# The edge loop's segment maximum taken one pass, its sums and merged rows two passes behind the sorting

### What is the reference?

```python
x_cat = jnp.concatenate([node_feat[src], node_feat[dst], edge_feat], axis=-1)
r = x_cat @ Wr.T + br
q = (node_feat @ Wq.T + bq).reshape(n, H, D)      # n = 1250, H = 8, D = 64
k = (r @ Wk.T + bk).reshape(e, H, D)              # e = 20000
v = (r @ Wv.T + bv).reshape(e, H, D)
a = jnp.einsum('ehd,ehd->eh', q[dst], k) * scaler
amax = jax.ops.segment_max(a, dst, num_segments=n)
ae = jnp.exp(a - amax[dst])
asum = jax.ops.segment_sum(ae, dst, num_segments=n)
attn = ae / asum[dst]
m = v * attn[..., None]
out = jax.ops.segment_sum(m, dst, num_segments=n).reshape(n, H * D)
```

### What was edited?

The loops of every engine run for one pass more. TensorE's order in pass p becomes keys of p, turned runs of p - 1, sums of p - 2, first values of p, spread maximum of p - 1, second values of p, sorting of p. VectorE adds v of p - 1 and makes the low part of the weighed rows of p - 2, makes the one-hots of p - 1, scans p - 1, forms the scores of p, and then merges p - 2 and takes the maximum of p - 1. ScalarE weighs the second tile of p - 2 first, and the first tile of p - 1 right after the exponential. GpSimd fetches old rows one pass later and stores two passes behind. Two waits are added on TensorE for the bank that sorting and denominators share. The products are no longer split to take the small ones in.

```diff
@@ -1111,14 +1111,15 @@
 
             fetch_kv(0)
             fetch_q(0)
-            for p in range(PAIRS + 1):
+            for p in range(PAIRS + 2):
+                if p + 1 < PAIRS:
+                    fetch_q(p + 1)
+                if 1 <= p <= PAIRS:
+                    fetch_old(p - 1)
                 if p + 1 < PAIRS:
                     fetch_kv(p + 1)
-                    fetch_q(p + 1)
-                if p < PAIRS:
-                    fetch_old(p)
-                if p >= 1:
-                    store(p - 1)
+                if p >= 2:
+                    store(p - 2)
             pool.wait_ge(put[PAIRS % 2], landed(PAIRS - 2))
             pool.wait_ge(put[(PAIRS - 1) % 2], landed(PAIRS - 1))
 
@@ -1146,20 +1147,19 @@
                     act.wait_ge(den_scaled, p - 1)
                 act.activation(expd[p % 2][:, 0:n, :, :], diff[p % 2][:, 0:n, :, :], ACT.Exp, scale=SCALE).then_inc(exp_ready, 1)
 
-            def weigh_v(p):
+            def weigh_v(t):
+                p, u = t // 2, t % 2
                 act.wait_ge(exp_ready, p + 1)
-                for u in range(tiles_of(p)):
-                    t = 2 * p + u
-                    act.wait_ge(v_added, t + 1)
-                    if p >= 1:
-                        act.wait_ge(wv_lo_ready, t - 1)
-                    for h in range(H):
-                        act.activation(wv[:, u, h * DH:(h + 1) * DH], vv[:, u, h * DH:(h + 1) * DH], ACT.Copy,
-                                       scale=expd[p % 2][:, u, 0, h:h + 1]).then_inc(wv_ready, 1)
-                    act.wait_ge(wv_ready, H * (t + 1))
-                    if p >= 1:
-                        act.wait_ge(summed, t - 1)
-                    act.activation(wv_hi[:, u, :], wv[:, u, :], ACT.Copy).then_inc(wv_hi_ready, 1)
+                act.wait_ge(v_added, t + 1)
+                if p >= 1:
+                    act.wait_ge(wv_lo_ready, t - 1)
+                for h in range(H):
+                    act.activation(wv[:, u, h * DH:(h + 1) * DH], vv[:, u, h * DH:(h + 1) * DH], ACT.Copy,
+                                   scale=expd[p % 2][:, u, 0, h:h + 1]).then_inc(wv_ready, 1)
+                act.wait_ge(wv_ready, H * (t + 1))
+                if p >= 1:
+                    act.wait_ge(summed, t - 1)
+                act.activation(wv_hi[:, u, :], wv[:, u, :], ACT.Copy).then_inc(wv_hi_ready, 1)
 
             def scale_old(p):
                 for u in range(tiles_of(p)):
@@ -1169,16 +1169,17 @@
                         act.activation(rows, rows, ACT.Copy, scale=expd[p % 2][:, u, 1, h:h + 1]).then_inc(old_scaled, 1)
 
             high_part(0)
-            for p in range(PAIRS + 1):
-                if p >= 1:
-                    weigh_v(p - 1)
+            for p in range(PAIRS + 2):
+                if p >= 2 and tiles_of(p - 2) == 2:
+                    weigh_v(2 * p - 3)
                 if p + 1 < PAIRS:
                     high_part(p + 1)
-                if p >= 1:
-                    scale_old(p - 1)
-                if p < PAIRS:
-                    copy_runs(p)
-                    weights(p)
+                if p >= 2:
+                    scale_old(p - 2)
+                if 1 <= p <= PAIRS:
+                    copy_runs(p - 1)
+                    weights(p - 1)
+                    weigh_v(2 * p - 2)
 
         @block.vector
         def _(dve):
@@ -1190,21 +1191,24 @@
                 dve.tensor_tensor(efT_lo[b][:, 0:n, :, :], efT[b][:, 0:n, :, :], efT_hi[b][:, 0:n, :, :].bitcast(F32),
                                   ALU.subtract).then_inc(lo_ready, 1)
 
-            def one_hots(p):
-                b, n = p % 2, tiles_of(p)
+            def rank_one_hots(p):
+                n = tiles_of(p)
                 if p >= 1:
                     dve.wait_ge(sorted_done, 2 * p)
                 dve.tensor_tensor(to_rank[:, 0:n, :], iota_row[:, :].unsqueeze(1).to_broadcast([P, n, P]),
                                   bc(rank[:, 2 * p:2 * p + n], P), ALU.is_equal).then_inc(onehots, 1)
+
+            def row_one_hots(p):
+                b, n = p % 2, tiles_of(p)
                 dve.wait_ge(row_in[b], 32 * (p // 2 + 1))
+                if p >= 1:
+                    dve.wait_ge(top_done, 2 * p)
+                dve.tensor_scalar(from_end[:, 0:n, :], end_line[b][:, 0:n * P].rearrange("p (u e) -> p u e", e=P),
+                                  iota_col[:, 0:1], None, ALU.is_equal).then_inc(onehots, 1)
                 if p >= 2:
                     dve.wait_ge(summed, 2 * (p - 1))
                 dve.tensor_tensor(same[b][:, 0:n, :], dst_line[b][:, 0:n * P].rearrange("p (u e) -> p u e", e=P),
                                   bc(dst_f[:, 2 * p:2 * p + n], P), ALU.is_equal).then_inc(onehots, 1)
-                if p >= 1:
-                    dve.wait_ge(top_done, 2 * p)
-                dve.tensor_scalar(from_end[:, 0:n, :], end_line[b][:, 0:n * P].rearrange("p (u e) -> p u e", e=P),
-                                  iota_col[:, 0:1], None, ALU.is_equal).then_inc(onehots, 1)
 
             def add_k(t):
                 p, u = t // 2, t % 2
@@ -1293,71 +1297,59 @@
             dve.memset(kk[:, :, :, DH:HW], 1.0).then_inc(ones_placed, 1)
             dve.wait_ge(ones_placed, 1)
             low_part(0)
-            for p in range(PAIRS + 1):
-                here, both = p < PAIRS, p < PAIRS and tiles_of(p) == 2
-                if p >= 1 and tiles_of(p - 1) == 2:
+            for p in range(PAIRS + 2):
+                here, last, older = p < PAIRS, 1 <= p <= PAIRS, p >= 2
+                if last:
+                    add_v(2 * p - 2)
+                if older:
+                    wv_low_part(2 * p - 4)
+                if last:
+                    row_one_hots(p - 1)
+                if last and tiles_of(p - 1) == 2:
                     add_v(2 * p - 1)
+                if older and tiles_of(p - 2) == 2:
+                    wv_low_part(2 * p - 3)
+                if last:
+                    scan(p - 1)
                 if here:
-                    one_hots(p)
-                if p >= 1:
-                    wv_low_part(2 * p - 2)
-                if here:
-                    add_k(2 * p)
-                    times_q(2 * p)
-                    sum_scores(2 * p)
-                if p >= 1 and tiles_of(p - 1) == 2:
-                    wv_low_part(2 * p - 1)
-                if both:
-                    add_k(2 * p + 1)
-                    times_q(2 * p + 1)
-                    sum_scores(2 * p + 1)
+                    for t in range(2 * p, 2 * p + tiles_of(p)):
+                        add_k(t)
+                        times_q(t)
+                        sum_scores(t)
+                    rank_one_hots(p)
                 if p + 1 < PAIRS:
                     low_part(p + 1)
-                if p >= 1:
-                    scale_den(p - 1)
-                if both:
-                    add_v(2 * p)
-                if here:
-                    scan(p)
-                if p >= 1:
-                    merge_rows(p - 1)
-                if here:
-                    maximum(p)
-                if here and not both:
-                    add_v(2 * p)
+                if older:
+                    scale_den(p - 2)
+                    merge_rows(p - 2)
+                if last:
+                    maximum(p - 1)
             for c in range(C):
                 dve.tensor_tensor(xnT[:, c, :], xT_hi[:, c, :].bitcast(F32), xT_lo[:, c, :].bitcast(F32), ALU.add)
 
         @block.tensor
         def _(pe):
-            def product(out, t, col, half_way, near_end):
+            def product(out, t, col):
                 b, u = t // 2 % 2, t % 2
                 for c in range(C):
-                    if c == 3:
-                        half_way()
                     pe.matmul(out[:, :], efT_hi[b][:, u, c, :], Me_hi[:, c, col:col + D], start=c == 0, stop=False)
                     pe.matmul(out[:, :], efT_hi[b][:, u, c, :], Me_lo[:, c, col:col + D], start=False, stop=False)
                 pe.wait_ge(lo_ready, t // 2 + 1)
                 for c in range(C):
-                    if c == 2:
-                        near_end()
                     last = pe.matmul(out[:, :], efT_lo[b][:, u, c, :], Me_hi[:, c, col:col + D],
                                      start=False, stop=c == C - 1)
                 return last
 
-            def nothing():
-                return None
-
             def keys(t):
                 pe.wait_ge(hi_ready, t // 2 + 1)
                 if t >= 2:
                     pe.wait_ge(k_added, t - 1)
-                product(psK[t % 2], t, 0, nothing, nothing).then_inc(k_done, 1)
-
-            def values(t, half_way, near_end):
+                product(psK[t % 2], t, 0).then_inc(k_done, 1)
+
+            def values(t):
                 if t >= 2:
                     pe.wait_ge(v_added, t - 1)
-                product(psV[t % 2], t, D, half_way, near_end).then_inc(v_done, 1)
```

(28 more changed lines are left out.)

### Where does the old version spend its time?

The page is one execution under the profiler, slowest core; times in us unless marked ns, Lnnn a source line. Parts: engine busy times, 40 slices in busy tenths (PEclk is TensorE's granted clock), DMA queues, the critical chain, the costliest instruction groups (busy, mean ns, idle before and its releaser), DMA issues. The chain is left out here.

```text
span 1841.1 us, 25731 instructions
## 1 busy us (share of the span) xinstructions
PE 1639.0 (89%) x7160; PEld 1193.7 (65%) x7162; DVE 1265.4 (69%) x2943; ACT 1027.1 (56%) x3595; POOL 685.7 (37%) x723
## 2 busy tenths in 40 slices
PE   7989979999999999999999999999994777888523
PEld 6867766777777777777777777777772333444311
DVE  5875726777777777777777777777774455322687
ACT  3882225776777777776777677766773344100011
POOL 0001224555555555555555555555551000000033
PEclk9999989999999999999999999999997888999855
DMA  5664326666666666666666666666653324000001
GB/s 181 205 228 154 123 84 210 210 221 205 193 199 220 211 205 198 221 213 199 201 207 222 209 204 207 217 206 209 202 192 126 134 88 138 0 1 0 23 11 45
DMA packets 129662, 300.20 MB, mean 163 GB/s; under 512 B 29088, under 2 KB 50727, under 8 KB 129522
## 3 DMA queue, kind: packets, MB, share of 16 engines
q0 software_dynamic: 63600, 180.17, 26.9%
q1 hardware_dynamic: 60738, 107.59, 20.7%
q10 hardware_dynamic: 5184, 10.81, 1.5%
HBM read 271.40 MB, written 66.58 MB: 184 GB/s over the span
## 5 line engine op out<-in xcount | busy, mean ns | idle before, releaser
L1157 ACT ACTIVATE wv<-vv,expd 128x64 f32<-128x64 f32 x1256 | 316.3, 334 | 3.2 <-DVE vv L1241 0.6
L1169 ACT ACTIVATE old<-old,expd 128x64 f32<-128x64 f32 x1256 | 307.8, 334 | 0.0
L1107 POOL DMA_INDIRECT merge<-new,put_id x157 | 159.1, 1014 | 364.6 <-DVE new L1291 331.2
L1338 PE MATMUL psV<-M_hi,efT_hi 128*128 128x512 f32 x628 | 266.2, 424 | 0.0
L1338 PE MATMUL psK<-M_hi,efT_hi 128*128 128x512 f32 x628 | 250.2, 398 | 6.3 <-ACT efT_hi L1132 6.3
L1339 PE MATMUL psV<-M_lo,efT_hi 128*128 128x512 f32 x628 | 249.5, 397 | 0.0
L1339 PE MATMUL psK<-M_lo,efT_hi 128*128 128x512 f32 x628 | 248.6, 396 | 0.0
L1344 PE MATMUL psV<-M_hi,efT_lo 128*128 128x512 f32 x628 | 191.5, 406 | 0.0
L1078 POOL DMA_INDIRECT kv<-kv_table,src_id x157 | 155.9, 993 | 88.3 <-issue 46.1
L1248 DVE TENSOR_TENSOR wv_lo<-wv,wv_hi 128x512 fp32r<-128x512 f32 x157 | 107.9, 687 | 104.6 <-ACT wv_hi L1162 104.6
L1344 PE MATMUL psK<-M_hi,efT_lo 128*128 128x512 f32 x628 | 172.1, 395 | 0.0
(11 more groups left out here) (260 smaller groups left out, 3059.3 us busy)
## 6 DMA issues: line engine op xcount, KB each, us to landing
efT<-in_ef_turned_dram SPq DMA_DIRECT2D x78, 512.0 KB, 3.6
merge<-empty ACTq DMA_DIRECT2D x4, 2640.0 KB, 9.7
rows<-merge SPq DMA_DIRECT2D x40, 264.0 KB, 3.7
row_block<-dst_rows POOLq DMA_DIRECT2D x13, 768.0 KB, 5.9
dst_line<-dst_rows SPq DMA_DIRECT2D x78, 128.0 KB, 3.3
end_line<-end_rows SPq DMA_DIRECT2D x78, 128.0 KB, 5.0
kv_table<-kv_out SPq DMA_DIRECT2D x10, 512.0 KB, 3.2
raw<-in_L_gnn_Wr_dram SPq DMA_DIRECT2D x12, 256.0 KB, 5.3
```

The lines of the kernel that those rows point to most:

```text
L1107: pool.indirect_dma_start(out=merge[2 * (p % 2) + u][:, :], out_offset=bass.IndirectOffsetOnAxis(ap=put_id[:, t:t + 1], axis=0), in_=new[p ...
L1157: act.activation(wv[:, u, h * DH:(h + 1) * DH], vv[:, u, h * DH:(h + 1) * DH], ACT.Copy, scale=expd[p % 2][:, u, 0, h:h + 1]).then_inc(wv_ ...
L1169: act.activation(rows, rows, ACT.Copy, scale=expd[p % 2][:, u, 1, h:h + 1]).then_inc(old_scaled, 1)
L1338: pe.matmul(out[:, :], efT_hi[b][:, u, c, :], Me_hi[:, c, col:col + D], start=c == 0, stop=False)
```

### What were the times without the change?

| What | Value |
|---|---|
| median of three runs | 1843.64 us |
| the profiled execution | 1842.98 us, span 1841.1 us |
| TensorE busy | 1639.0 us (89%) |
| VectorE busy | 1265.4 us (69%) |
| ScalarE busy | 1027.1 us (56%) |
| GpSimd busy | 685.7 us (37%) |
| granted TensorE clock in 700 to 1300 us | 1.00 |

### Did it help?

The kernel now needs 0.93% more time.

The changed kernel took 1860.06 us (median of 10 runs, 1855.77 to 1867.04) against 1842.88 us for the kernel before in the same session (1840.42 to 1846.29): a ratio of 1.0093, 95% interval 1.0078 to 1.0108. It is 17.2 us slower, and its runs spread over 11 us, twice as wide as those of the kernel before.

The account below looks back on a forecast made before the run. The prediction took VectorE and ScalarE, waiting for each other, to bound the edge loop at 14.2 us a pass, taken as 14.28. On 1843.64 us, loop +1 and ends +3, plus a little for unseen waits, gave 1849 us, range 1835 to 1866.

Parts of the forecast that it names:

- The step that failed: Edge loop: old rows, gathers, sums and TensorE's work were to fit inside the ring of 14.2 us a pass.
- the ring: Edge loop, VectorE and ScalarE waiting for each other: 11.07 + 2.3 + 0.7 + 0.1 for restarts = 14.2 us a pass.
- TensorE's own work: Edge loop: estimated at 13.9 us a pass from small timeline gaps, so freeing TensorE could bring some 0.35 us a pass.
- the other side named in the forecast: Edge loop: waits overlap other work, TensorE's 13.9 us sets the period, about 1820 us; faster was given 0.20.
- The loop's term: Edge loop: 14.28 us a pass against 14.26, nothing gained, about +1 us in all.
- The ends: Before and after the loop's steady passes: first maximum some 5 us later, last stretch 30 us instead of 32.1, together +3 us.

### Why was the prediction right in direction and small in size?

The forecast was 1849 us with 1835 to 1866 as its range, and slower by over 0.2% at 0.50; the changed kernel took 1860.06 us against 1842.88. Direction and range held, the size did not: 17.2 us instead of about 5, and for a reason that the forecast had ruled out.

**The main cause: the feature load now runs into the old-row gathers.** SyncE issues the next features' load behind its wait for the scan. The change moved the scan, and the 512 KB load with it, from 9 us ahead of the first old-row gather (the next load then came 4.8 us behind it) to 1.7 us behind it in the median. The old rows' landing went from a median of 4.4 to 6.1 us (at most 7.6), and the maximum, which needs them, waited in 28 passes, 15.1 us in all. With the load alone issued early the changed kernel took 1844.68 us, 1.0007 of the kernel before, the landing was 4.4 us again and those waits were 0.6 us. In the other direction, delaying this load in the kernel before, and with it the two 128 KB loads behind it in SyncE's list, made it 1.0142 times as long, 1870.05 us. The step that failed was that old rows and gathers fit inside the ring, the pass of some 14.2 us that VectorE and ScalarE set by waiting for each other: it put their waits at nothing, and did not ask where SyncE's load would go when its wait moved. The measured waits were 15.1 us. The Trainium skill, in DMA: Bandwidth & Descriptors, section Queues, rings and completion order, says that each DMA engine takes its queue rows in turns, packet by packet; by that rule, two transfers on different queues slow each other, and the trace agrees: the load's own landing also went from 3.6 to 6.4 us. How much they slow each other depends on their order in a way that stays open: with the old rows gathered ahead of the q rows (1846.72 us), the load was issued 0.3 us ahead of the first gather in the median from 650 to 865 us, and the old rows landed after 4.1 us; with the scan moved up as well (1838.96 us), it came 1.75 us behind the first gather, and they landed after 6.8 us.

**The ring of VectorE and ScalarE: right.** Forecast were a wait of 2.3 and one of 0.7 us and an undisturbed pass of 14.2 us, since VectorE, done with the maximum, must wait until ScalarE has weighed the rows that it will overwrite. Measured: 2.45, 0.69 and 14.21 us. It also passed each late maximum on to TensorE, whose turning of the runs waited for the scan in 57 passes, by up to 1.7 us: with VectorE's scan moved into the first wait, 1843.24 us were measured although the old rows still landed after 6.5 us, and TensorE's passes stayed at 14.17 to 14.20 us, all but two.

**TensorE's own work, put at 13.9 us a pass: wrong, it is 14.17 to 14.20.** With the feature load issued early and the scan at the start of VectorE's pass, no wait for another engine is left on TensorE, scores are ready 5.6 us before they are sorted, and its pass is 14.17 to 14.20 us, in the order of the change. The kernel before already had 14.17 to 14.19 in all but three passes behind the first. So the small gaps that I took for waits (0.37 us ahead of the sorting) are, as far as these runs show, the cost of going from the products to the small transposes and one-hot products, whatever the order. There was nothing in the steady pass for the change to win; the other side named in the forecast, some 1820 us, was out of reach. What that best kernel did win, 1836.22 us, came from elsewhere: in the profiles, about 6 us in the loop, where the three TensorE passes that were 1.7 to 3.1 us too long are missing, and 4 us behind the 77th maximum, less 4 us at the start.

**The loop's term was mis-sized.** It was put at +1 us (14.28 us a pass against 14.26) and measured +12.9 (14.43); the difference is the waits for the old rows, 15.1 us, of which the average does not show all, because the three long passes of the kernel before, 6.7 us together, were in its 14.26.

**The ends: +3 us forecast.** The first maximum was to come 5 us later and came 5.5 us later, 1.8 of which were there before the loop began. From the 77th maximum to the last merged row I forecast 2 us less and measured 0.4 more (32.8 against 32.4). With the load issued early the same stretch took 31.5 us, and with the scan moved up 28.0, so the order of the last passes allows the 2 us. In the changed kernel the new last passes leave TensorE idle, and its clock falls while it still has a tile of values to make. Busy time by engine with instructions, granted clock, DMA share and GB/s of the changed kernel at its last passes:

```profile
1385.00:1399.00 14.00, 12.46 (x59) 9.24 (x57) 10.70 (x24) 10.16 (x41) 7.03 (x7) 1.00 0.39 115
1399.00:1408.00 9.00, 8.31 (x28) 6.65 (x28) 4.51 (x12) 3.09 (x14) 2.83 (x3) 0.62 0.20 62
1408.00:1426.00 18.00, 5.02 (x15) 3.64 (x15) 6.70 (x20) 14.06 (x54) 2.96 (x3) 0.55 0.06 19
```

The granted clock was 1.00 until 1399, then 0.62: after an idle 2.14 us ahead of 1399.60 the value products follow each other every 0.43 us instead of 0.23, so most of that stretch ran at the lower level, 1.2 GHz. The Trainium skill, in TensorE: Matmul & The Clock Gate, section Part 1: The HAM clock gate, calls the lower level the default and the higher one what activity releases; the trace agrees.

**The three long passes of the kernel before.** Each follows a pause of GpSimd. Its timeline, the second store, the first old-row gather and the maximum of the last of them:

```profile
1188.89 1.00 POOL L1107 DMA_INDIRECT merge<-new,put_id  x1 [2.00 <-issue]
...
1195.74 1.55 POOL L1078 DMA_INDIRECT old<-merge,dst_id  x1 [0.30 <-issue]
...
1203.65 0.17 DVE L1265 TENSOR_TENSOR new<-old,psT 128x16 f32<-128x16 f32 x1 [4.40 <-issue]
```

The same pause stands ahead of 476.43 and 832.79, 356 us from one to the next. The gathers of old rows then came 2.1 us later than in other passes, with the feature load 2.7 us behind the first of them instead of 4.8, and the maximum waited 4.1 to 4.4 us instead of 1.36. The changed kernel pauses in the same way, ahead of 659.77, 1019.35 and 1382.43, and two of its 28 late maxima are behind such a pause. The kernel with the load early and the scan first (1836.22 us) does too, ahead of 652.37, 1007.03 and 1361.70, and has no long pass. What makes GpSimd pause stays open; no run was made for it.

### What carries over to other kernels?

When a change moves the instruction that some DMA queue's list waits for, it moves every transfer behind that wait. List where each load will be issued afterwards and which gathers it will meet, and give them landing times from a stretch where they overlap, not from the old one. A gap ahead of a small product is a wait only if its input arrives at that moment; compare with a pass whose inputs are early before counting it as time to be won. And a ring of two engines that equals the busiest engine's pass leaves no room for any late transfer; here, moving 0.6 us of VectorE's work into the idle part of the ring gave that room back. And a wait that stands in front of one load holds up all that follow in the list: an experiment that delays one load should look where the next ones went.

### What did the runs show of the hardware that I had not expected?

A load of 512 KB issued 1.7 us behind the first of two gathers raised the gathers' median landing by 1.7 us, and its own by 2.8 us, though the mean rate in the loop was only 206 to 208 GB/s in both kernels and the DMA engines' busy share 0.63 to 0.64: the average hides the collision entirely. TensorE's pass came out the same to 0.01 us, 14.18 and 14.19, in two very different orders of the small products.
